# A layer norm's second half moved behind the output projection, and one wait of the gate matmuls taken out

### Which function is being tuned?

```python
# x: (8, 2048, 1024) f32
x = x + _L0_attn_ref(_layernorm(x), ...)   # retention: 16 heads of 64
x = x + _L0_ffn_ref(_layernorm(x), ...)    # 8 experts, top 2, and a shared expert
# attention part:
q, k, v = per-head 64x64 projections of layernorm(x)
ret  = (q @ k.T * D) @ v                   # D: causal decay, one gamma per head
norm = groupnorm(ret) * gn_scale + gn_bias
gate = x @ w1                              # x here is layernorm(x)
out  = (gate * sigmoid(gate) + norm) @ w2
```

### Which lines change?

The gate matmuls no longer list the marks of ln2's eight blocks (`m_ln2_prev`) among their waits; the v matmuls, which write banks P2 and P3, still do. The call of `ln_partB` for ln1 of the next tile moves, unaltered, from ahead of the output projection to behind its last block.

```diff
@@ -427,7 +427,7 @@
                         m_g = p.do("tensor", gmk,
-                                   waits=[m_w1a, ln1[k]] + m_ln2_prev +
+                                   waits=[m_w1a, ln1[k]] +
                                          ([prev_gate_ev[m % 2]] if k == 0 else []),
                                    mark=(k == 7))
@@ -849,11 +849,6 @@
                         omk0(c - 3, extra=([prev_op[0], hoist_fin]
                                            if c == 3 else []))
 
-                if j + 1 < nj:
-                    ln1_next = ln_partB(ln1_ctx, P[0], P[1],
-                                        mk_ln1_dst(4096 * ((j + 1) % 2)),
-                                        bc_waits=[m_om[6]])
-
                 if STAGE < 6:
                     break
                 m_x1 = [None] * 8
@@ -909,6 +904,11 @@
                         if m == 7:
                             emit_stat2(6, msq2_l)
                             mm_stat2 = emit_stat2(7, msq2_l)
+
+                if j + 1 < nj:
+                    ln1_next = ln_partB(ln1_ctx, P[0], P[1],
+                                        mk_ln1_dst(4096 * ((j + 1) % 2)),
+                                        bc_waits=[m_om[6]])
 
                 if STAGE < 7:
                     break
```

### What did one profiled run look like?

One profiled execution on the slowest core, in us unless ns is written; L12 is line 12 of the kernel. 1 busy time (PEld: TensorE's weight loads), 2 busy tenths in 40 slices (PEclk: granted clock), 3 DMA queues, 4 the chain that ended last, 5 costly groups with the idle time before them and its releaser, 6 DMA issues.

```text
span 1993.0 us, 20950 instructions; the slowest of 8 cores (1976.3 to 1993.0 us)
## 1 busy us (share of the span) xinstructions
PE 1525.0 (77%) x7043; PEld 618.0 (31%) x7156; DVE 844.1 (42%) x1534; ACT 393.9 (20%) x771; POOL 24.9 (1%) x34
## 2 busy tenths in 40 slices
PE   0565657547646654699989999999999999999960
PEld 0121122112202111344434444444444444444420
DVE  0466656755674674322223333333333333332333
ACT  2433233223223111110011111111111111111100
POOL 1000000000000000000000000000000000000000
PEclk9755665576558556799989999999999999999985
DMA  9000020002000005200220312222130222223015
GB/s 144 1 1 1 0 43 1 1 0 43 1 0 22 1 0 106 44 1 1 37 49 1 52 34 43 43 43 43 18 67 1 43 43 43 43 43 64 0 64 168
DMA packets 41353, 67.27 MB, mean 34 GB/s; under 512 B 3858, under 2 KB 16530, under 8 KB 41250
## 3 DMA queue, kind: packets, MB, share of 16 engines
q0 software_dynamic: 26432, 48.65, 14.8%
q1 hardware_dynamic: 14818, 17.29, 2.7%
HBM read 101.96 MB, written 12.58 MB: 57 GB/s over the span
## 4 chain that ended last, share of the span: by engine, by line
PE 61%; DVE 14%; DMA 13%; issue 5%; DVEq 4%; ACT 3%; POOL 0%; ACTq 0%; SPq 0%; POOLq 0%
PE P L1202 19%; PE P L1234 17%; DMA we_sb<-we 9%; PE P L424 3%; PE P L622 3%; PE P L1067 3%; PE P L1078 3%; PE P L1120 3%; PE P L669 3%; PE P L870 3%; DVE scr L361 2%; DMA xj<-x 2%; DMA x1rl<-x1s 2%; DVEq L836 1%; DVE s_sb L653 1%
## 5 line engine op out<-in xcount | busy, mean ns | idle before, releaser
L1202 PE MATMUL P<-x2st,we_sb 128*128 128x512 bf16 x2007 | 451.1, 383 | 9.8 <-DMA we_sb<-we 7.6
L1234 PE MATMUL P<-htil,we_sb 128*128 128x512 bf16 x1944 | 433.7, 381 | 7.6 <-DMA we_sb<-we 5.3
L1213 ACT ACTIVATE hs_scr<-P 128x512 bf16<-128x512 f32 x256 | 152.9, 597 | 765.9 <-PE P L1202 765.9
L1202 PEld LDWEIGHTS P<-x2st,we_sb 128*128 128x128 bf16 x2048 | 199.2, 98 | 254.0 <-issue 23.1
L1246 DVE TENSOR_TENSOR acc<-acc,P 128x512 f32<-128x512 f32 x248 | 170.5, 688 | 252.1 <-PE P L1234 244.3
L1234 PEld LDWEIGHTS P<-htil,we_sb 128*128 128x128 bf16 x1984 | 194.2, 98 | 243.4 <-issue 12.5
L1220 DVE TENSOR_TENSOR htil<-hs_scr,bcomb 128x512 bf16<-128x512 bf16 x256 | 108.9, 425 | 352.1 <-ACT hs_scr L1213 352.1
L424 PE MATMUL P<-xlnj,w1a_sb 128*128 128x512 bf16 x249 | 66.3, 418 | 60.9 <-DVE x2st L398 48.5
L646 DVE SCALAR_TENSOR_TENSOR s_sb<-P,gmn_sb,masks_sb 128x512 bf16<-128x512 f32 (+3 forms) x128 | 70.4, 550 | 70.9 <-PE P L628 63.8
L622 PE MATMUL P<-qt,kst 64*128 64x512 bf16 x128 | 73.4, 586 | 34.7 <-ACT ktok L559 27.8
L870 PE MATMUL P<-xlnj,w2a_sb 128*128 128x512 bf16 x220 | 64.9, 445 | 38.0 <-DVE xj L880 37.8
(11 more groups left out here) (165 smaller groups left out, 1282.2 us busy)
## 6 DMA issues: line engine op xcount, KB each, us to landing
we_sb<-we POOLq DMA_DIRECT2D x16, 2048.0 KB, 14.0
out<-acc SPq DMA_DIRECT2D x4, 2048.0 KB, 8.7
xj<-x POOLq DMA_DIRECT2D x4, 1024.0 KB, 24.9
x1s<-xj SPq DMA_DIRECT2D x4, 1024.0 KB, 4.5
wgu_sb<-wgu POOLq DMA_DIRECT2D x1, 4096.0 KB, 29.6
x1rl<-x1s SPq DMA_DIRECT2D x4, 1024.0 KB, 11.1
w1a_sb<-w1a POOLq DMA_DIRECT2D x1, 2048.0 KB, 21.5
w2a_sb<-w2a POOLq DMA_DIRECT2D x1, 2048.0 KB, 33.8
```

The source lines that it names most:

```text
L1202: last = e.matmul(bank[:, :], we1_sb[:, 1024 * k + 128 * f:1024 * k + 128 * f + 128], x2st[:, ST * k + 512 * j:ST * k + 512 * j + 512], st ...
L1213: e.activation(hs_scr[:, hsl:hsl + 512], bank[:, :], AF.Silu),
L1234: last = e.matmul(bank[:, :], we2_sb[:, 1024 * f + 128 * m:1024 * f + 128 * m + 128], htil[:, pslot + 512 * f:pslot + 512 * f + 512], star ...
```

### How long did it take before?

| | |
|---|---|
| time, median of 3 executions | 1999.04 us (1994.89 to 2182.91) |
| the profiled execution's own time | 1994.57 us |
| its span on the slowest core (of 1976.3 to 1993.0 us) | 1993.0 us |
| busy: TensorE (PE) / VectorE (DVE) / ScalarE (ACT) | 1525.0 / 844.1 / 393.9 us |
| chain that ended last: PE / DVE / DMA | 61% / 14% / 13% |
| L424, gate matmuls: busy / idle before them | 66.3 / 60.9 us |
| L870, output projection: busy / idle before them | 64.9 / 38.0 us |

### What happened to the run time?

Change in run time: -1.5%.

The changed kernel takes 1967.76 us (median of 10 executions; the kernel before 1996.29 us, also of 10). The ratio of its time to that of before is 0.9847, with a 95% interval of 0.9825 to 0.987: 1.5% faster. The ratio leaves out two of each kernel's ten executions, which took 2061 us or more. The profiled execution took 1963.15 us, its slowest core 1961.6 us.

A forecast was written before the change was run, and what follows sets the result against it. The prediction took each passage as bound by its chain of projection, ln1, ln2 statistics and ln2, before the next heads. Ten us gained in each of three passages, 30 us, gave 1968 us, between 1955 and 1984.

The forecast's parts named there:

- The passage as a chain: First passage between tiles: projection and sums end at about 228.5 us, ln1 245, ln2 265, heads start about 266, not 276.
- Both waits go: TensorE's waits at the three passages vanish: 37.8 us in the output projection, 48.5 us of gate matmuls for ln2.
- the projection's end 12 us earlier: First passage: output projection and its sums end about 12 us earlier, perhaps 2 us more, at about 228.5.
- VectorE sets the end of a passage: The next tile's heads need VectorE and ln2's banks, so they start at about 266 us where it was 276.
- Gates 2 to 7 ready between 263 and 271: First passage: these gates run beside ln2 from about 250.5 us, taking 12.6 us, or 20 at a low clock.
- The way in which it could have ended slower: Thin gate matmul stream keeps the clock low through both projections: about 14 us lost per passage, some 2040 us in all.

### Why was the prediction right?

**The main cause.** Taking one wait out is the whole gain. A passage is the stretch from a tile's group norm to the first head of the next tile; the kernel has three, and before the change they took 203.73 us. In each VectorE does two layer norms: ln1, whose result the next tile's gate matmuls read, and ln2, whose result only the expert part reads. The gate matmuls had waited for ln2 all the same, and without that wait six of their eight blocks (gates 2 to 7) run while VectorE does ln2. With that wait taken out alone, and ln1 left ahead of the output projection, the kernel took 1963.01 us, a ratio of 0.9789 (0.9756 to 0.9821), and its passages were 38.9 us shorter than before. With ln1 moved behind the projection and the wait left in, it was slower: 1.0067 (1.0039 to 1.0095). The whole change gained 31.4 us in the passages: 7.5 us less than its first part.

**The passage as a chain, forecast piece by piece: right.** The prediction did not add up the two waits (37.8 + 48.5 = 86.3 us), but laid the pieces of one passage end to end. Projection and sums were to end at about 228.5 us, and ended at 228.7; ln1 at 245, measured 245.0; ln2 from 249 to 265, measured 249.2 to 265.2; the next tile's heads at about 266, measured 265.2. Ten microseconds for each passage and 30 in all were forecast; the three gained 11.6, 10.2 and 9.6, and the part behind them started 30.0 us earlier. 1968 us were forecast, 1967.76 measured. That the two lie 0.24 us apart is luck: the forecast took 30 us from about 1998 (three executions of the kernel before had given a median of 1999.04), and 28.5 were gained from the 1996.29 of ten.

**"Both waits go", with the projection's end 12 us earlier as the first piece: right as a row of times, wrong if it is read as a source of the gain.** The projection did end 14 us earlier (228.7 against 242.6), and TensorE's wait for VectorE in it did go. But 35.9 us of waiting for ln1 in the first gate block came in place of its 37.8 us, and the kernel that kept the wait (38.2 us in its trace) was the faster. The prediction did not cost the two parts of the change apart. It could have been seen from the trace of before, where ln2 ended at about 263.0, 55.5 us after the group norm. A kernel that begins the heads there needs no other change, and with the wait taken out alone the passages took 55.24, 54.28 and 55.34 us.

**Why the moved layer norm costs 2.5 us a passage.** Read from the first passage of each kernel, with the wait out in both. With ln1 ahead of the projection, VectorE starts it at once, and the end of the projection's block 0 and its block 1 (4.14 us of TensorE's work) run beside it: 16.35 us of ln1, then 18.57 for the rest of the projection with its sums, 4.35 for ln2's statistics, 15.97 for ln2, 55.24 in all. With ln1 behind, the projection runs first with VectorE busy 5.5 us of 20.9, and nothing but gate 0 runs beside ln1: 21.5 + 15.7 + 4.2 + 16.0 = 57.4. Both orders hold ln1, ln2 and most of the projection one behind the other; that is why moving ln1 hardly matters, and loses the little overlap that it had. In the other two passages the low clock of gate 1 adds to it, as told below.

**VectorE sets the end of a passage: right.** In the changed kernel's first passage gates 2 to 7 are done at 261.0, and the heads' v matmuls still wait 3.78 us for ln2. With each of ln2's subtractions done twice, VectorE's work in the three passages grew by 16.45 us and the passages by 18.8.

**Gates 2 to 7 ready between 263 and 271: too late, without effect.** In the first passage they took 10.65 us at a granted clock of 1.00 (2.4 GHz) where 12.6 to 20 were allowed for, and were done at 261.0. They lie under ln2, so that nothing came of it.

**The way in which it could have ended slower did not come about, but the low clock was not free.** The feared case was that the thin stream of gate 0, which follows ln1 block by block, would leave TensorE at its low level, at some 14 us a passage. It did while it lasted: from 234.3 to 245.1 the granted clock was 0.50 (1.2 GHz), and a gate matmul took 0.58 us. But that stretch is paced by VectorE, 1.54 us for each block, so the low clock cost nothing in it. The 48 matmuls of gates 2 to 7 ran in 10.65 us, at full clock; in the second passage they took 12.49 us and were still done before ln2. Where it did cost something is gate 1, which stands in TensorE's queue ahead of the broadcast of ln2's statistics (L349, L351). ScalarE had them ready at 247.59, and the broadcast began at 248.50, right behind gate 1; in the second passage, where gate 1 ran at 0.50 throughout, at 422.10 and 423.62; in the third at 597.07 and 598.60. With the wait taken out alone, gates 0 and 1 ran at 1.00 and the broadcast came 0.15 us after the statistics (245.74 and 245.89). An estimate from these rows: the low clock cost about 3.5 of the 7.5 us by which the changed kernel's passages are the longer.

**The order of issue decides what a queue holds up.** In the changed kernel the variance of ln2 (L334, 0.67 us) is issued behind ln1's seventeen instructions, and ScalarE waits 16.34 us for it in the first passage. The Trainium skill ("TensorE: Matmul & The Clock Gate", in the table at its head) says that VectorE's queue is strictly first in, first out; the trace agrees, since L334's input (ScalarE's square, done at 229.4) was there 15.6 us before it ran at 244.96.

### What carries over to other kernels?

Where two engines take turns, lay the pieces of one passage end to end and ask which of them could run beside another; the sum of the waits (86.3 us here) says little, since one wait can be replaced by another: 37.8 us of waiting for VectorE in the projection became 35.9 us in the first gate block, and the kernel that kept the former was the faster. A wait for a result that the instruction does not read is the first thing to take out: here it was worth 38.9 us in the passages by itself. When a change has two parts, cost each alone from the same rows; here one of the two gave 7.5 us back. Not shown is what an order would give that lets the projection's evictions go between ln1's blocks, so that the two run side by side.

The Trainium skill ("Perfetto Trace Analysis", section "Optimization Strategy") says that interleaving regimes in which different engines are the most contended may improve the time. The runs agree for gates against ln2 (TensorE against VectorE, with that wait alone removed, about 13 us each time). They add that moving work gained nothing here while no more of it came to run side by side: ln1 moved alone made the passages 10.8 us longer.

### What was not expected of the hardware?

The same instructions met another clock in another passage. In the first passage of the changed kernel gate 1 and the last matmul of gate 0 took 3.38 us, and the 48 matmuls of gates 2 to 7 10.65 us, 0.22 us each (10.65 / 48); VectorE waited 3.58 us for the broadcast of ln2's statistics (L351). In the second passage the timeline has:

```profile
419.69 4.00 PE L424 MATMUL P<-xlnj,w1a_sb 128*128 128x512 bf16 x9 [0.96 <-DVE xlnj L384]
...
421.49 0.61 ACT L342 CAST stat_b<-scrF 1x512 bf16<-1x512 f32 x1
...
423.62 0.60 PE L349 MATMUL P<-stat_b,ones_sb 1*128 1x512 bf16 x1
...
424.76 3.37 DVE L355 RECIPROCAL P<-P 128x512 f32<-128x512 f32 x1 [4.62 <-PE P L351]
...
424.95 12.49 PE L424 MATMUL P<-xlnj,w1a_sb 128*128 128x512 bf16 x48 [0.29 <-ACT gatej L437]
```

The code and the order are the same, and the mean granted clock of the passage was 0.80 in the first and 0.75 in the second. The 1.84 us by which gates 2 to 7 took longer are hidden under ln2. The slower gate 1 is not: VectorE waited 1.04 us longer for the broadcast behind it. The passages differ by 0.27 us in all (57.35 and 57.62), since in the second ln1 began 0.4 us earlier and ln2 took 0.35 less.
